# Attention with q turned in the projection stage, stacked by DMA through HBM, and key steps taken in pairs

### What is the reference?

```python
q = rms_norm(jnp.dot(x, q_kernel))      # x is the layernormed input, 16 heads of 32
k = rms_norm(jnp.dot(x, k_kernel))      # 4 key heads of 32, each serves 4 query heads
v = jnp.dot(x, v_kernel)
...
q = (q * qcos + rotate_half(q) * qsin).astype(x.dtype)
k = (k * kcos + rotate_half(k) * ksin).astype(x.dtype)
logits = jnp.einsum('btkgh,bskh->bkgts', q * scale, k)
probs = jax.nn.softmax(logits.astype(jnp.float32), axis=-1)
encoded = jnp.einsum('bkgts,bskh->btkgh', probs, v)
return jnp.dot(encoded.reshape(B, T, N * H), out_kernel)
```

### Which lines change?

The projection turns q too: per tile four more transposes, a copy that rounds to the high part (ScalarE), a subtraction that makes the low part (VectorE), and two stores to a new HBM tensor. Attention loads each unit's stack from there with four DMAs. The high-low rows, transposes and copies of q in attention are gone. TensorE's order becomes four halves of products (two key steps), then two value steps, and each 128-token part of the output projection takes a slot of its own. In the projection `k_ps` is one bank instead of two.

```diff
+def load_q(sp, q_turned, q_stack, q_in, b, g):
+    block = q_stack[g % 2].shape[2]
+    rows = q_turned.rearrange("a (g h d) t -> a g d h t", g=KV_HEADS, d=HEAD)
+    for r in range(4):
+        sp.dma_start(q_stack[g % 2][r * HEAD:(r + 1) * HEAD, :, :].bitcast(F32),
+                     rows[r // 2, g][:, :, b * block:(b + 1) * block]).then_inc(q_in[g % 2], 16)
...
 # build_qkv, SyncE
+                def store_q(t):
+                    sp.wait_ge(q_split, t + 1)
+                    for part, src in enumerate((q_hi, q_lo)):
+                        sp.dma_start(q_out[part, t], src[t % 2][:, :, :].bitcast(F32)).then_inc(q_stored[t % 2], 16)
+                for t in range(2, TILES):
+                    sp.wait_ge(u_made, t - 1)
+                    sp.dma_start(x[t % 2][:, :], x_tile[t]).then_inc(x_landed[t % 2], 16)
+                    if t >= 6:
+                        store_q(t - 6)
+                for t in range(TILES - 6, TILES):
+                    store_q(t)
+                for k in range(2):
+                    sp.wait_ge(q_stored[k], 16 * TILES)
+                for g in range(2):
+                    load_q(sp, q_turned, q_stack, q_in, 0, g)
 # build_qkv, ScalarE, last work of step t
                     if has(t, 4):
                         act.wait_ge(k_turned, t - 3)
                         act.activation(k_stack[:, :, bass.ds((t - 4) * P, P)],
...
+                        act.wait_ge(qt_turned, t - 3)
+                        freed(act, q_stored[k], q_freed(t, k))
+                        act.activation(q_hi[k][:, :, :].rearrange("p g c -> p (g c)"), q_ps[:, :],
+                                       ACT.Copy).then_inc(qhi_made, 1)
 # build_qkv, VectorE: u(t), statistics of t+1, qeps, rotated k and q, u_lo(t), k rows, then
-                        dve.tensor_tensor(tile_of(q_all, t - 3), by_cos[1 - k][:, 0:QC], by_sin[1 - k][:, 0:QC],
+                        freed(dve, qt_turned, t - 4)
+                        dve.tensor_tensor(q_rot[1 - k][:, :], by_cos[1 - k][:, 0:QC], by_sin[1 - k][:, 0:QC],
...
+                    if has(t, 4):
+                        dve.wait_ge(qhi_made, t - 3)
+                        dve.tensor_tensor(q_lo[k][:, :, :].rearrange("p g c -> p (g c)"), q_ps[:, :],
+                                          q_hi[k][:, :, :].rearrange("p g c -> p (g c)").bitcast(F32),
+                                          ALU.subtract).then_inc(q_split, 1)
                     if has(t, 2):
...
 # build_qkv, TensorE, last work of step t
                     if has(t, 4):
                         pe.wait_ge(k_rows_made, t - 3)
-                        freed(pe, k_stored, t - 5)
+                        freed(pe, k_stored, t - 4)
...
+                        freed(pe, q_split, t - 4)
+                        for g in range(KV_HEADS):
+                            last = pe.transpose(q_ps[:, g * P:(g + 1) * P], q_rot[k][:, g * P:(g + 1) * P],
+                                                ident[:, :])
+                        last.then_inc(qt_turned, 1)
 # build_attention, order of the slots
-    Q_AT = (6, 8)
-    OUT_AT = (12, 14)
+    OUT_AT = (11, 13, 15, 17)
 # build_attention, SyncE
+                for unit in range(2, BLOCKS * KV_HEADS):
+                    b, g = divmod(unit, KV_HEADS)
+                    sp.wait_ge(qk_done, 2 * STEPS * (unit - 1))
+                    load_q(sp, q_turned, q_stack, q_in, b, g)
...
 # build_attention, ScalarE: stack_q is gone; the pv copy comes one step later
-                        if s == 0:
+                        if s == 1:
                             if g:
                                 save_pv(b, g - 1)
 # build_attention, VectorE: rows_q is gone
 # build_attention, TensorE
-                        if s in Q_AT:
...
-                            turn_q(i % 3, c)
...
                         logits(b, n, 0)
-                        if n >= 2:
-                            values(b, n - 2)
-                        else:
-                            with pe.If(b > 0):
-                                values(b - 1, N + n - 2)
+                        logits(b, n, 1)
+                        if n % 2 == 0:
+                            continue
+                        for m in (n - 3, n - 2):
+                            if m >= 0:
+                                values(b, m)
+                            else:
+                                with pe.If(b > 0):
+                                    values(b - 1, N + m)
                         if n % QUAD == QUAD - 1:
                             i = n // QUAD - 1
...
-                        logits(b, n, 1)
```

More of the change, by code:

```diff
@@ L37, with build_qkv @@
 B_ROW, C_ROW, DT_ROW = 0, 32, 64
-def build_qkv(nc, new_sem, x_in, w_qkv, rope, ident, ident_in, neg_half, q_all, k_stack, v_all):
+def load_q(sp, q_turned, q_stack, q_in, b, g):
[4 more added lines that the diff above has]
+                     rows[r // 2, g][:, :, b * block:(b + 1) * block]).then_inc(q_in[g % 2], 16)
+def build_qkv(nc, new_sem, x_in, w_qkv, rope, ident, ident_in, neg_half, q_turned, q_stack, q_in, k_stack, v_all):
     T, C = x_in.shape
@@ L54, in build_qkv @@
     x_tile = x_in.rearrange("(t p) c -> t p c", p=P)
+    q_out = q_turned.rearrange("a (g p) (t c) -> a t p g c", p=P, c=P)
     with ExitStack() as ctx:
@@ L86, in build_qkv @@
         k_rows = pair("k_rows", [P, KV_HEADS, 4, HEAD], F32R)
+        q_rot = pair("q_rot", [P, QC])
+        q_hi = pair("q_hi", [P, KV_HEADS, P], F32R)
+        q_lo = pair("q_lo", [P, KV_HEADS, P], F32R)
         def bank(n, cols):
@@ L92, in build_qkv @@
         proj = bank("proj", 1024)
-        k_ps = bank("k_ps", 512)
+        k_ps = ctx.enter_context(nc.psum_tensor("qkv_k_ps", [P, 512], F32))
+        q_ps = ctx.enter_context(nc.psum_tensor("qkv_q_ps", [P, 512], F32))
         w_in = [sem(f"w_in{c}") for c in range(K_TILES)]
@@ L122, in build_qkv @@
         k_stored = sem("k_stored")
-        LAGS = 4
+        qt_turned = sem("qt_turned")
+        qhi_made = sem("qhi_made")
+        q_split = sem("q_split")
+        q_stored = [sem(f"q_stored{k}") for k in range(2)]
+        LAGS = 5
         FIRST, LAST = 3, TILES // 2 - 1
@@ L147, in freed, with q_freed @@
                 engine.wait_ge(signal, count)
+        def q_freed(t, k):
+            return 32 * ((t - 4) // 2) if isinstance(t, int) else 16 * (t - 4 - k)
         def tile_of(tensor, t):
@@ L234, in step @@
                         act.activation(k_stack[:, :, bass.ds((t - 4) * P, P)],
-                                       k_ps[k][:, :].rearrange("p (g s) -> p g s", g=KV_HEADS),
+                                       k_ps[:, :].rearrange("p (g s) -> p g s", g=KV_HEADS),
                                        ACT.Copy).then_inc(k_stored, 1)
+                        act.wait_ge(qt_turned, t - 3)
+                        freed(act, q_stored[k], q_freed(t, k))
+                        act.activation(q_hi[k][:, :, :].rearrange("p g c -> p (g c)"), q_ps[:, :],
+                                       ACT.Copy).then_inc(qhi_made, 1)
                 steps(step)(act)
@@ L341, in step @@
                         pe.wait_ge(k_rows_made, t - 3)
-                        freed(pe, k_stored, t - 5)
+                        freed(pe, k_stored, t - 4)
                         for g in range(KV_HEADS):
-                            last = pe.transpose(k_ps[k][:, g * P:(g + 1) * P],
+                            last = pe.transpose(k_ps[:, g * P:(g + 1) * P],
                                                 k_rows[k][:, g].rearrange("p r d -> p (r d)").bitcast(F32),
@@ L347, in step, with build_attention @@
                         last.then_inc(k_turned, 1)
+                        freed(pe, q_split, t - 4)
[3 more added lines that the diff above has]
+                        last.then_inc(qt_turned, 1)
                 steps(step)(pe)
-def build_attention(nc, new_sem, x_in, x_out, w_out, ident, q_all, k_stack, v_all, x_next, neg_half):
+def build_attention(nc, new_sem, x_in, x_out, w_out, q_turned, q_stack, q_in, k_stack, v_all, x_next, neg_half):
     T, C = x_in.shape
@@ L378, in build_attention @@
     y_blk = x_out.rearrange("(b j p) c -> b p j c", p=P, j=J)
-    Q_AT = (6, 8)
-    OUT_AT = (12, 14)
-    WO_AT = (20, 24, 28, 36)
+    OUT_AT = (11, 13, 15, 17)
     uses = []
     for n in range(N):
-        if n % STEPS in Q_AT:
-            uses.append(("q", n // STEPS, Q_AT.index(n % STEPS)))
         if n in OUT_AT:
@@ L405, in build_attention @@
         ones = sb("ones", [P, HEAD])
-        q_rows = sb("q_rows", [P, J, GROUP, 4, HEAD], F32R)
-        q_stack = [sb(f"q_stack{k}", [P, GROUP, BLOCK], F32R) for k in range(2)]
         probs = sb("probs", [P, RING, WIDE])
@@ L437, in build_attention @@
         out_done = sem("out_done")
[L438 to L441, removed]
         wo_in = sem("wo_in")
@@ L471, in released @@
                 engine.wait_ge(exp_done, exps(b, n, k))
-            elif kind == "q":
```

(70 more changed lines are left out.)

### What does the profiler show before the change?

One profiled execution on the slowest core, in us unless ns is written; L12 is line 12 of the kernel. 1 busy time (PEld: TensorE's weight loads), 2 busy tenths in 40 slices (PEclk: granted clock), 3 DMA queues, 4 the chain that ended last, 5 costly groups with the idle time before them and its releaser, 6 DMA issues. The chain is left out here.

```text
span 1985.0 us, 27776 instructions
## 1 busy us (share of the span) xinstructions
PE 1822.2 (92%) x9420; PEld 1196.6 (60%) x9420; DVE 1315.0 (66%) x1731; ACT 1017.8 (51%) x1369; POOL 468.9 (24%) x338
## 2 busy tenths in 40 slices
PE   6979999999999999799999768989888989799998
PEld 5743334334433443587888546766766767588886
DVE  6868886887788688345334478777778687443443
ACT  4568886886788688232222264354353543352221
POOL 5630000000000000142011246506417236361110
PEclk9989999999999999799999888998998989899999
DMA  2110001000100100331011230010010100331110
GB/s 94 36 43 1 1 2 43 1 1 2 43 1 2 64 1 1 130 109 57 13 63 64 78 109 1 28 37 11 21 32 11 53 0 21 122 112 64 64 43 22
DMA packets 36503, 79.38 MB, mean 40 GB/s; under 512 B 3376, under 2 KB 3504, under 8 KB 36272
## 3 DMA queue, kind: packets, MB, share of 16 engines
q1 hardware_dynamic: 36400, 78.00, 11.6%
HBM read 61.21 MB, written 16.78 MB: 39 GB/s over the span
## 5 line engine op out<-in xcount | busy, mean ns | idle before, releaser
L549 ACT ACTIVATE at_probs<-at_slot 128x1024 f32<-128x1024 f32 x512 | 496.6, 1029 | 128.7 <-PE at_slot L694 125.6
L694 PE MATMUL at_slot<-at_q_stack,k_stack 128*128 128x512 f32 x1024 | 318.5, 425 | 6.1 <-ACT at_probs L549 5.0
L694 PEld LDWEIGHTS at_slot<-at_q_stack,k_stack 128*128 128x128 f32 x1024 | 168.2, 188 | 245.0 <-ACT at_probs L549 184.9
L588 DVE TENSOR_TENSOR at_sums<-at_sums,at_probs 128x2048 f32<-128x2048 f32 x128 | 295.1, 2305 | 16.7 <-ACT at_probs L549 14.6
L1098 PE MATMUL f_gu_ps<-f_u_hi,f_gu_hi 128*128 128x512 f32 x704 | 281.6, 400 | 10.4 <-issue 7.2
L1098 PE MATMUL f_gu_ps<-f_u_lo,f_gu_hi 128*128 128x512 f32 x704 | 281.4, 400 | 0.0
L705 PE MATMUL at_pv<-at_probs,v_all 128*32 128x512 f32 x2048 | 272.7, 605 | 0.1
L588 DVE TENSOR_TENSOR at_sums<-at_probs 128x2048 f32<-128x2048 f32 x64 | 146.8, 2294 | 104.5 <-ACT at_probs L549 104.5
L1026 DVE SCALAR_TENSOR_TENSOR f_h<-f_gu_ps,f_scale,f_act_g 128x512 f32<-128x512 f32 x88 | 66.0, 750 | 215.2 <-ACT f_act_g L967 215.0
L967 ACT ACTIVATE f_act_g<-f_gu_ps,f_scale 128x512 f32<-128x512 f32 x88 | 60.6, 689 | 236.4 <-PE f_gu_ps L1098 236.4
L1098 PEld LDWEIGHTS f_gu_ps<-f_u_hi,f_gu_hi 128*128 128x128 f32 x704 | 134.4, 191 | 44.0 <-issue 9.2
(11 more groups left out here) (228 smaller groups left out, 3252.4 us busy)
## 6 DMA issues: line engine op xcount, KB each, us to landing
f_stage<-w_ffn SPq DMA_DIRECT2D x22, 512.0 KB, 3.8
f_stage<-w_ffn SPq DMA_DIRECT2D x22, 256.0 KB, 4.0
qkv_x<-x SPq DMA_DIRECT2D x16, 256.0 KB, 2.6
at_y<-x SPq DMA_DIRECT2D x4, 1024.0 KB, 5.5
x_next<-x_after_attention SPq DMA_DIRECT2D x4, 1024.0 KB, 7.9
f_y<-x_after_attention SPq DMA_DIRECT2D x4, 1024.0 KB, 5.6
x_next<-x_after_ffn SPq DMA_DIRECT2D x4, 1024.0 KB, 6.8
ss_res<-x_after_ffn SPq DMA_DIRECT2D x16, 256.0 KB, 2.6
```

The lines of the kernel that those rows point to most:

```text
L549: act.activation(wide, slots[i % 3][:, :, :].rearrange("p h t -> p (h t)"), ACT.Exp, scale=SCALE).then_inc(exp_done, 1)
L588: dve.tensor_tensor(acc[:, :], first, probs[:, n % RING, :], ALU.add).then_inc(dve_added, 1)
L694: last = pe.matmul(slots[i % 3][:, h, :], k_stack[:, g, s * P:(s + 1) * P], q_stack[g % 2][:, 2 * half + h, :], start=True, stop=True)
```

### How long did it take before?

| What | Value |
|---|---|
| median of 3 runs | 1989.42 us |
| profiled execution, its time and its span | 1986.7 us, 1985.0 us |
| whole span: TensorE, VectorE, ScalarE busy | 92%, 66%, 51% |
| projection, 60 to 90 us: TensorE busy, its matmul records | 26.71 us, 164 |
| projection, 60 to 90 us: VectorE and ScalarE busy | 26.99 us, 16.27 us |
| attention, 400 to 500 us: TensorE, VectorE, ScalarE busy | 98.09 us, 77.55 us, 74.05 us |
| granted clock, 60 to 90, 90 to 110, 110 to 160, 160 to 800 us | 1.00, 0.95, 0.89, 1.00 |
| start of values, then of the denominators right behind them | 399.90 us, 400.78 us |
| spacing of 128x512 matmuls that follow each other (starts 96.44, 96.67, 96.91 us) | about 0.23 us |

### Faster or slower?

New time over old: 1.0302, so slower.

The changed kernel takes 2048.94 us (median of 4 runs, 2047.5 to 2054.74), the kernel before 1990.31 us in the same comparison: a ratio of 1.0302, 95% interval 1.0279 to 1.0325. It is slower by 59 us. The time lies in the predicted range and on the predicted side, 23 us above the predicted 2026.

What follows compares the result with a forecast made beforehand. The prediction took TensorE to bound attention, and TensorE with VectorE the projection. It summed 1989 + 48 (projection) - 12 (attention) + 1 (stage boundary) = 2026 us, range 1996 to 2052.

Steps and rivals of the forecast that it cites:

- The loop in the projection: Projection: copy, subtraction, cosine product and u follow TensorE's own 6.0 us, 9.7 us a step instead of 5.9; +46, then +2.
- The stage boundary: Between projection and attention: q is stored and loaded instead of built, turned and copied, about +1 us.
- No more turned q in attention: Attention: 272 transposes of q removed, 36.8 us busy, about 38 us saved with the slot waits.
- Pairing: Attention: 0.32 us saved per pair, fourth half step stalls 0.45 to 0.65; +15 to +38 us over 116 pairs.
- Attention as a whole: Attention: removed q transposes and the paired key steps together net about -12 us.
- The strongest rival of the forecast: Attention: no stall of the fourth half step, 79 us gained; projection loses 48; kernel 1958 us; faster by over 0.2%: 0.12.

### Why was the prediction right?

The main cause of the slowdown is an order of work in the projection, which closes a loop through three engines. VectorE's subtraction that makes the low part of q waits for ScalarE's copy, which waits for the q transposes, the last work of TensorE's step; and behind the subtraction, in VectorE's program, stand the cosine product and u of the next tile, with which TensorE's next step begins. With that subtraction alone taken one step later, and all else of the change kept, the step fell from 10.05 to 6.43 us, the granted clock in the projection rose from 0.84 to 1.00, and the kernel took 2013.84 us instead of 2048.94. That is 35 of the 59 us.

The second cause is the pairing of key steps in attention. Four half steps of products follow each other on three PSUM slots; the fourth waits for the first one's exp, and a pair of key steps takes 4.51 us where two alternating steps take 4.25. With the alternating order put back alone (and the copy of pv at its old step) the kernel took 2022.15 us, 27 us less. With the two edits together it took 1980.65 us, 10 us less than the kernel before, so what is left of the change is a small gain: q turned once and loaded from HBM, with the new slots of the output projection. These were not tried apart.

The total was off by 23 us. Almost all of that lies in attention, where a gain of 12 us was forecast and 10.4 us were lost, and 3 us in the boundary between the stages. The projection came out almost to the microsecond, partly by luck. Point by point, as the prediction put it:

- **The loop in the projection, 9.7 us a step instead of 5.9, in twelve steps: +46, and +2 for the last four.** Right in mechanism and in the sum. The ten full steps took 10.06 us each instead of 5.8, which is 42.5 us; the step ahead of them, which also has the loop, took 8.4 instead of 5.5 us. So there are eleven such steps and not twelve, and the ten full ones are longer by 4.3 us and not by 3.8: two errors that cancel. Up to the end of the transposes the projection lost 47.5 us (113.6 to 161.1 us), where 48 were forecast. The parts of a step came out otherwise, too. From the end of the q transposes to the next turn it took 2.8 us (106.81 to 109.64 us) and not 3.7, since the cosine product took 0.81 us and not 1.5. In exchange TensorE's own part took 7.3 us (99.51 to 106.81 us) and not 6.0. With the subtraction one step later, and the clock at 1.00, the same part took 5.7 us (63.49 to 69.20 us); the rest is the lower clock level. The prediction had read the clock of 1.00 in the kernel before and kept it. In this step the granted clock was 1.00 as the turn began at 99.51 us, 0.62 at 100 to 101 us, 0.50 at 101 to 103 us and 1.00 from 104 us on. The Trainium skill, page "TensorE: Matmul & The Clock Gate", section "HAM oscillation — how this bites in real kernels", describes a matmul kernel in which every tile begins cold after a wait of about 3 to 5 us for a DMA. The trace agrees that the fall comes back in step after step. It differs in that 2.8 us of idle time were enough here, and that this step began at the upper level and fell 0.7 us later by its matmuls' spacing (0.43 us from 100.23 us on, instead of 0.23).
- **The stage boundary, store and load instead of build, turn and copy: +1.** Too small; it was +4. TensorE is idle for 12.5 us between the last q transpose and the first product (161.08 to 173.54 us); before, the time from the last key transpose to the first product was 8.4 us (113.62 to 122.00), with 3.67 us of TensorE work in it. The forecast gives no terms for its +1. The trace has the last store issued at 162.86 us, the first of eight loads at 165.73 and the issue of those eight taking 5.27 us. The products then begin at the lower clock level, 0.50 from 162 to 178 us; before, it was 1.00 from 122 us on.
- **No more turned q in attention: 38 us saved.** Mis-sized, and the largest error of the forecast. With the alternating order put back, attention took 657.5 us against 675.7 before: without the pairing, the change is worth 18.2 us there. The 36.8 us of busy time counts each group's last matmul to its modelled end, 1.04 us a group, and the forecast put waits for slots on top. But a group moved what followed by 0.88 us only, some 28 us for 32 groups. Start to start is the price of work in a row, not the busy time. Of the other 10 us, 6 lie in a wait that the forecast did not name: the output projection of a block now comes at key step 11 instead of 12 and waits for the low part of the encoding, 2.0 us in each of three blocks, where before it did not wait. In those blocks the sum closes: 8 groups at 0.88 less 2.0 are 5.0 us, and they became 4.8 to 4.9 us shorter. The first block became shorter by 3.7 us only; its products begin at the lower clock level. That was not tried by itself.
- **Pairing: 0.32 us saved on alternations, 0.45 to 0.65 lost on the fourth half step, together +15 to +38.** Right. The fourth half step starts at 2.00 us into the pair and not at 1.40, so 0.60 is lost, and the pair is 0.26 us longer. By the run with the alternating order, pairing costs 28.6 us of the stage; the forecast took the middle of its bracket, 26. With the first exp of each pair cut to one head, which leaves out the exp of the other, the pair took 4.09 us and the kernel 2004.00 us: the same matmuls in the same order, with 0.17 us of the wait left. Of the 28.6 us, 11.9 fall on the first block and 5.5 to 5.6 on each of the other three. Two things in them the forecast did not name. Where the loop over blocks begins anew TensorE stands for 2.6 to 3.2 us three times, against 1.2 to 1.5 before and with the alternating order. And in the first block four of the stalls are 0.80 us of idle time (202 to 221 us) instead of 0.35, for which no run shows the reason.
- **Attention as a whole: -12.** Wrong in sign, +10.4 (675.7 to 686.1 us): the forecast had -38 and +26, the runs show -18.2 and +28.6.

The strongest rival of the forecast was that the fourth half step would not stall, attention would give 79 us and the kernel take 1958 us. It did not happen. Even with the shorter exp, which takes away most of the stall, attention gave 34 us (641.4 against 675.7) and not 79, since 0.17 us of the stall were left in each of 128 pairs (22 us) and the turned q was worth 18 us instead of 38. Both shares are estimates.

### What carries over to other kernels?

When an engine's program gets one more instruction that waits for another engine's *last* work of a step, look at what stands behind it: if the other engine's *first* work of the next step is there, the pipeline has become a loop, and its step is the sum of the chain and not the work of the busiest engine. Taking the late consumer one step later cuts the loop and makes its buffers come free later; that cost little here (1.3 us in the last steps of the projection). Before grouping work to save switches, count the buffers: a group of n uses on n-1 slots waits for its own first consumer, and here that wait (0.60 us) was twice the saving (0.32).

### What did the runs show of the hardware?

- A TensorE idle for 2.8 us in each step of 10 us, busy 72% of the time, was granted the lower clock level for about 3 us of ten steps in a row. In the kernel before, with idle stretches of 0.2 to 1.1 us and 89% busy, the clock was 1.00 throughout the same stretch (60 to 90 us).
- Transposes alone can bring the clock up. In the kernel before, the 16 transposes of q from 117.21 us on, 3.67 us of work, are all that TensorE did between 113.62 and 122.00 us; the granted clock was 0.50 up to 121 us, 0.76 from 121 to 122 and 1.00 from there on.
- VectorE's cosine product of 128x640 took 0.81 us when GpSimd was idle. It took 1.38 us (67.40 us, with the subtraction one step later) and 1.50 us (74.90 us, in the kernel before) when GpSimd's sine product had begun 0.2 us earlier, but 0.83 us (69.27 us, in the kernel before) when it began 0.14 us ahead of the sine product. u took 0.54 us with GpSimd idle (108.96 us) and 1.08 us behind the cosine product, with the sine product still running (68.70 us, with the subtraction one step later). GpSimd's times are rough, and why the two slow each other is not shown by these runs. The loop in the changed kernel had pulled the two engines' work apart, which gave back a little of its cost.
